# Attention and top-2 expert routing on one core: the running totals of the queues become the first column of the counts, and the reciprocals of the row sums move up on VectorE

## The chip, the cores and the metric

The kernel runs on one core of a Trainium2 chip. The metric is the device time of one execution in microseconds (us), the median of several executions. The engines are named TensorE (PE in the rows), VectorE (DVE), ScalarE (ACT), GpSimd (POOL) and SyncE (SP, which only issues transfers).

## The reference

The input is 32 batches of 256 tokens of 128 values. An attention layer (8 query heads in 2 groups, keys and values through 32 latent values) is followed by a layer norm, a mixing layer, a second norm, and a feed-forward layer of 8 experts of which each token uses its two likeliest.

```
scores = einsum(q, k) * scale;  probs = softmax(causal(scores))
x = layernorm(x + (probs @ v) @ wo)
res = x;  n = layer_norm(x, g1, be1);  x = res + n + (n @ mix_w + mix_b)
res = x;  n = layer_norm(x, g2, be2);  flat = n.reshape(-1, 128)
topw, topi = top_k(softmax(flat @ router_w), 2)
h = silu(einsum('td,edf->tef', flat, w1) + b1);  y = einsum('tef,efd->ted', h, w2) + b2
x = layernorm(x_before + res + einsum('te,ted->td', combine(topw, topi), y))
```

## The kernel before

**Stages.** First the attention stage: a software pipeline over the 32 batches, in which step `b` does the scores of batch `b`, the output projection of `b-2`, the first norm of `b-2`, the mixing of `b-3` and the router logits of `b-4`. Each token's row is also written to the queues of its two experts in device memory, by indirect transfers that GpSimd issues. After the last batch VectorE plans 72 blocks of 256 queue rows; the expert stage runs these, and a last stage adds the two results of each token and normalizes. The order of the work within a step is written out by hand for every engine; engines wait for one another by semaphores that count upwards.

**A step in two halves.** Each batch has two groups of heads. The scores of all heads of a group fill the same four banks of PSUM (`X`), so there is one set of scores at a time. In each half step TensorE writes scores (L664 to L674), VectorE takes the negated maxima (L1079, L1080) and subtracts them for half of the heads (L1089, L1091), ScalarE for the other half (L943), and only then may TensorE write the next scores (it waits for `sub_dve` and `sub_act`). A pair of steps has four half steps. They are named here by VectorE's part: **E1** (even step, group 1), **E2** (the group 0 of the next batch, still in the even step), **O1** and **O2** (the same of the odd step).

**What VectorE does besides.** Behind the subtraction of E1 and O1: the statistics of the second norm (L1122, L1125), then `latents` (L1104), which multiplies the attention output `ys` by the reciprocals of the row sums `rec_bc`, then part of the routing. Behind that of E2 and O2: second norm (L1136), first norm (L1149), router logits (L1114), first statistics (L1122, L1125), `reciprocals` (L1098), then again a part of the routing.

**The loop of the row sums.** SyncE writes the sums from `ys` to device memory (L380), reads them back spread over 128 partitions (L382), VectorE takes the reciprocals (L1098, it waits for `sums_in`), SyncE writes those (L385) and reads them back, each for 32 partitions, with four transfers (L390); they land in `rec_bc`, for which `latents` waits.

**The routing** of a pair of batches is the list `ROUTE` of 30 small operations, each one counted by the semaphore `r_dve`, and each waits for the one before it. Operations 0 and 1 stand in O2, 2 to 16 in the next E1, 17 to 19 in E2, 20 to 29 in O1. Behind operation 16 TensorE counts ranks with two small matmuls (`count_ranks`, L765 and L766) into the second half of the bank of the output projection (ring entry `wvo`). Ranks are copied out of PSUM (L1191), the counts are laid out by expert (L1193), the queues' totals so far (`base`) are added to the first column (L1194), a scan sums them up (L1196), `place` is rank plus total less count (L1199, L1200), and the last column becomes the next `base` (L1201).

**The ring of four banks.** All other products of TensorE share four banks in a fixed order (`RING`). The next user of the bank of `wvo` in half 1 is `queries` (L740) of the following step, that is, in O1. It waits until the readers of `wvo` are done; for an even batch one of these is the routing, by `r_dve` at 18, that is, until L1191 is done.

Of the kernel before, what the change touches and what calls it, by code (L numbers as in the profile page):

```python
# [10 lines left out]
ALU = mybir.AluOpType  # L11
# [3 lines left out]
P = 128  # L15
# [7 lines left out]
EXPERTS = 8  # L23
# [57 lines left out]
def build(nc, x, wq, wk_down, wv_down, wk_up, wv_up, wo, g1, be1, mix_w, mix_b, g2, be2, router_w, w1, b1, w2, b2, out):  # L81
    NB, T, D = x.shape
# [21 lines left out]
    with ExitStack() as ctx:  # L104


        stay, attention, setup = ctx.enter_context(ExitStack()), ExitStack(), ExitStack()

        def sb(name, shape, dt=F32, part=None):
            return (part or stay).enter_context(nc.sbuf_tensor(name, shape, dt))  # L110
# [6 lines left out]
        bank = [X[:, i] for i in range(4)] + R  # L117
# [83 lines left out]
        RT = 2 * QT  # L201
# [11 lines left out]
        top_w = sb("top_w", [P, 2, RT], part=attention)  # L213
        rank0 = sb("rank0", [P, RT], part=attention)
        rank1 = sb("rank1", [P, RT], part=attention)
        ranks = sb("ranks", [P, 2, RT, EXPERTS], part=attention)
        counts = sb("counts", [P, EXPERTS, RT], part=attention)
        totals = sb("totals", [P, EXPERTS, RT], part=attention)
        keep = sb("keep", [P, EXPERTS, RT], part=attention)
        base = sb("base", [P, EXPERTS], part=attention)  # L220
        place = sb("place", small, part=attention)
        picked = sb("picked", small, part=attention)
        slots = sb("slots", [P, 2, 2, RT], U32, part=attention)
# [5 lines left out]
        region = sb("region", [P, EXPERTS], part=attention)  # L229
# [70 lines left out]

        A_DVE, A_POOL, B_DVE, B_POOL = 5, 6, 6, 5

        R_DVE = 30
        FIN = 2 + 2 * RT
        QUEUED = 16 * 2 * RT
        PLAN = 15
# [11 lines left out]
        def readers(name, half, b):  # L318

            if name in ("f0", "f1", "f2"):  # L320
                return [(exp_done, b, 6, 3 * half + int(name[1]) + 1)]
            if name == "pv":
                return [(yl_read, b.shift(half - 1), 2, 2 - half)]
            sem, d, per, k = {
                "k": (k_read, 1, 1, 1), "q": (q_read, 1, 1, 1), "x2t": (x2t_read, -4, 1, 1),
                "ct": (ct_read, -3, 1, 1),
                "v": (v_read, 1, 1, 1), "m1": (b_dve, -3, B_DVE, 2), "xt": (xt_read, 2, 1, 1),
                "wvo": (a_dve, -2, A_DVE, 1)}[name]
            found = [(sem, b.shift(d), per, k)]
            if name == "v":  # L330
                found.append((lg_read, b.shift(-4), 1, 1))
            if name == "wvo" and b.parity == 0 and not late(b):
                found.append((r_dve, b.pair_shift(-3), R_DVE, 18))
            return found

        def ring(name, half, b):

            i = RING.index((name, half))
            return R[i % 4]
# [699 lines left out]
        def _(dve):  # L1039
            v = nc.vector  # L1040
            links = [0]

            def link(ins):

                links[0] += 1
                ins.then_inc(set_dve, 1)
                dve.wait_ge(set_dve, links[0])
# [20 lines left out]
            link(v.tensor_copy(rb[:], bank[6][:, P:P + EXPERTS]))  # L1068
            link(v.tensor_tensor(rgc[:], rg[:], bank[6][:, P + EXPERTS:P + 2 * EXPERTS], ALU.subtract))
            link(v.memset(keep[:, :, 0:1], 0.0))  # L1070
            link(v.tensor_copy(base[:], region[:]))
            assert links[0] == SET_DVE, links[0]

            def maxes(c, g):
# [8 lines left out]
            def subtract(c, g):  # L1083
                if not c.exists():
                    return
                n = SUB_DVE[g]
                wait(dve, max_done, c.n(2, g + 1))
                wait(dve, fill_done, c.n(6, 3 * g - 3))
                v.tensor_tensor(diff[:, g, 0:n, 0:T], X[:, 0:n, 0:T],  # L1089
                                negm[:, g, 1, 0:n].unsqueeze(2).broadcast_to([P, n, T]), ALU.add)  # L1090
                v.tensor_tensor(diff[:, g, 0:n, T:T + P], X[:, 0:n, T:T + P],  # L1091
                                negm[:, g, 0, 0:n].unsqueeze(2).broadcast_to([P, n, P]), ALU.add).then_inc(sub_dve, 1)

            def reciprocals(c):
                if c.exists():
                    wait(dve, sums_in, c.n(16, 16))
                    wait(dve, rec_out, c.n(16))
                    v.reciprocal(recips[:], sums[:]).then_inc(rec_done, 1)  # L1098
# [28 lines left out]
            def second_norm(c, b):  # L1127
                if c.exists():
                    wait(dve, m1_done, c.n(1, 1))
                    wait(dve, a_pool, c.n(A_POOL, 6))  # L1130
                    wait(dve, b_pool, c.n(B_POOL, -B_POOL))
                    wait(dve, x2t_done, c.n(1, -1))
                    wait(dve, z2_done, c.n(1, -1))
                    o = ring("m1", 1, b)
                    for t in range(QT):
                        v.scalar_tensor_tensor(x2[:, c.parity, t], o[:, t * P:(t + 1) * P], rs1[:, 1, t:t + 1], x1c[:, t],  # L1136
                                               ALU.mult, ALU.add).then_inc(b_dve, 1)
# [23 lines left out]
            def by_expert(t):  # L1161
                return t.rearrange("p t e -> p e t")
# [4 lines left out]
            def late_pair(q):  # L1167

                return isinstance(q.group, int) and 2 * q.off + 6 >= NB

            RANKS = ring("wvo", 1, Item(0, 0, NB))
            ROUTE = [
                lambda q: v.tensor_reduce(top_max[:], pair_logits, axis=AX.X, op=ALU.max),
                lambda q: v.tensor_tensor(shifted[:], pair_logits, over(top_max[:]), ALU.subtract),
# [13 lines left out]
                lambda q: v.tensor_reduce(rank1[:], equal[:], axis=AX.X, op=ALU.max),  # L1188
                lambda q: v.tensor_tensor(second_hot[:], down8, over(rank1[:]), ALU.is_equal),
                lambda q: v.tensor_tensor(both_hot[:], first_hot[:], second_hot[:], ALU.add),  # L1190
                lambda q: v.tensor_copy(ranks[:].rearrange("p n t e -> p (n t e)"),  # L1191
                                        (bank[1] if late_pair(q) else RANKS)[:, T:T + 2 * RT * EXPERTS]),
                lambda q: v.tensor_copy(counts[:], by_expert(ranks[:, 1])),  # L1193
                lambda q: v.tensor_tensor(counts[:, :, 0], counts[:, :, 0], base[:], ALU.add),  # L1194

                lambda q: v.tensor_tensor_scan(totals[:].rearrange("p e t -> p (e t)"),  # L1196
                                               keep[:].rearrange("p e t -> p (e t)"),
                                               counts[:].rearrange("p e t -> p (e t)"), 0.0, ALU.mult, ALU.add),
                lambda q: v.tensor_tensor(place[:], ranks[:, 0], totals[:].rearrange("p e t -> p t e"), ALU.add),  # L1199
                lambda q: v.tensor_tensor(place[:], place[:], ranks[:, 1], ALU.subtract),  # L1200
                lambda q: v.tensor_copy(base[:], totals[:, :, RT - 1]),  # L1201
                lambda q: v.tensor_tensor(picked[:], first_hot[:], place[:], ALU.mult),
                lambda q: v.tensor_reduce(slots[:, q.parity, 0], picked[:], axis=AX.X, op=ALU.add),
                lambda q: v.tensor_tensor(picked[:], second_hot[:], place[:], ALU.mult),
# [50 lines left out]
            def route(q, first, last):  # L1255

                if not q.exists():
                    return
                for k in range(first, last):
                    wait(dve, r_dve, q.n(R_DVE, k))  # L1260
                    if k == 0:
                        wait(dve, lg_read, q.n(2, 2))
                    if k == 2:
                        wait(dve, r_act, q.n(1, 1))
                    if k == 17:
                        wait(dve, r_pe, q.n(1, 1))
                    if k == 25:

                        wait(dve, queued[q.parity], q.uses(QUEUED) - QUEUED)
                    with nc.allow_low_precision(reason="rows of the queues are whole numbers below 2 ** 24"):  # L1270
                        ROUTE[k](q).then_inc(r_dve, 1)

            def step(b):
                even = b.parity == 0
                if late(b):
                    late_step(b)
                    return
                maxes(b, 1)
                subtract(b, 1)
                second_stats(b.shift(-4))  # L1280
                latents(b.shift(-2))
                if even:
                    route(b.pair_shift(-3), 2, 17)
                else:
                    route(b.pair_shift(-3), 20, R_DVE)

                maxes(b.shift(1), 0)
                subtract(b.shift(1), 0)
                second_norm(b.shift(-3), b)
                first_norm(b.shift(-2), b)  # L1290
                router(b.shift(-4), b)
                first_stats(b.shift(-2))
                reciprocals(b.shift(-1))
                if even:
                    route(b.shift(1).pair_shift(-3), 17, 20)
                else:
                    route(b.shift(1).pair_shift(-3), 0, 2)
# [6 lines left out]
            def plan(ins):  # L1304
                planned[0] += 1
                ins.then_inc(plan_dve, 1)
                dve.wait_ge(plan_dve, planned[0])

            dve.wait_ge(r_dve, R_DVE * NB // 2)
            plan(v.tensor_copy(pads_i[:], base[0:1, :]))  # L1310
            plan(v.scalar_tensor_tensor(amount[:], region[:], -1.0, base[:], ALU.mult, ALU.add))
            many = [P, EXPERTS, TOKENS // BLOCK]
            plan(v.tensor_tensor(filled[:], amount[:].unsqueeze(2).broadcast_to(many),
                                 steps_of[:].unsqueeze(1).broadcast_to(many), ALU.is_gt))
# [116 lines left out]
```

## Time and profile before

| what | value |
|---|---|
| median of 3 runs | 880.3 us (879.72 to 880.3) |
| the profiled execution's own time | 880.81 us |
| its span, first to last instruction | 879.1 us |
| busy, share of the span | TensorE 80%, VectorE 71%, ScalarE 60%, GpSimd 56% |
| attention stage | about 20 to 510 us of the span |
| expert stage, then last stage | about 545 to 795 us, then to 879 us |

A share over the whole span mixes stages with different limits; the attention stage, in which the change lies, has to be read by itself.

### The profile page before, as it was taken

How to read it: one execution, taken by the hardware profiler on the slowest of the kernel's cores; microseconds unless marked ns; L12 is line 12 of the kernel's file. 1: busy time of each engine (PE TensorE's matmuls, PEld its weight loads, DVE VectorE, ACT ScalarE, POOL GpSimd, SP SyncE). 2: the span in 40 equal slices, each digit the busy share in tenths (PEclk: the TensorE clock that was granted, in tenths of full speed). 3: DMA queues.
4: the chain of work that ended last, by engine and by line, in shares of the span. 5: the costliest groups of instructions: out<-in, count | busy, mean ns of one | idle time of the engine just before them, and what ended most of it. 6: DMA issues, size and time to landing. Idle time of an engine off the chain costs nothing.

```text
span 879.1 us, 28861 instructions
## 1 busy us (share of the span) xinstructions
PE 705.9 (80%) x8257; PEld 626.1 (71%) x8258; DVE 623.9 (71%) x2224; ACT 524.0 (60%) x1295; POOL 488.2 (56%) x715
## 2 busy tenths in 40 slices
PE   5799999998899999989896731999999999992000
PEld 4677877776787777777785730999999999992000
DVE  2347678887889888898877675667767767774564
ACT  1456776766677677767675130776767667660343
POOL 2002345766677777777667565355555555554544
PEclk9989999999999999999999555999999999996555
DMA  5002333412121211212121113222222222222564
GB/s 126 19 27 61 100 86 88 120 49 71 49 66 47 69 56 56 65 50 71 46 56 58 38 44 105 63 73 80 70 73 81 76 69 74 73 67 77 172 187 143
DMA packets 99787, 65.99 MB, mean 75 GB/s; under 512 B 20114, under 2 KB 90361, under 8 KB 99720
## 3 DMA queue, kind: packets, MB, share of 16 engines
q1 hardware_dynamic: 91016, 48.09, 20.2%
q0 software_dynamic: 8704, 17.06, 5.9%
q8 instruction: 35, 0.57, 0.3%
q14 instruction: 32, 0.26, 0.1%
HBM read 41.18 MB, written 24.97 MB: 75 GB/s over the span
## 4 chain that ended last, share of the span: by engine, by line
PE 43%; DVE 21%; issue 13%; DMA 11%; POOL 4%; SPq 4%; ACT 3%; DVEq 1%; POOLq 0%; ACTq 0%
PE bank L897 14%; DMA rec_bc<-recips_scratch 4%; PE scores L886 4%; PE scores L885 4%; PE scores L887 4%; DMA recips_scratch<-recips 3%; PE bank L689 3%; SPq L390 3%; DMA yv<-y_scratch 2%; DVE negm L1080 2%; PE bank L873 2%; PE scores L664 2%; PE bank L730 2%; PE bank L704 2%; POOL queue_scratch L517 2%
## 5 line engine op out<-in xcount | busy, mean ns | idle before, releaser
L591 POOL DMA_INDIRECT y_scratch<-yb,dest x144 | 140.1, 973 | 120.7 <-DVE gate_b L1360 94.4
L1013 ACT ACTIVATE hT<-scores,b_cur 128x256 f32<-128x256 f32 x288 | 113.2, 475 | 75.5 <-PE scores L887 75.5
L933 ACT ACTIVATE probsT<-bank 128x512 f32<-128x512 f32 x192 | 113.2, 608 | 50.6 <-PE bank L689 50.0
L897 PE MATMUL bank<-w_sb,hT 128*128 x1152 | 140.2, 275 | 0.0
L897 PEld LDWEIGHTS bank<-w_sb,hT 128*128 128x128 f32 x1152 | 134.2, 192 | 0.0
L689 PE MATMUL bank<-ident,diff 128*128 128x128 f32 x768 | 118.6, 285 | 1.2 <-ACT ys L959 1.2
L943 ACT ACTIVATE diff<-scores,negm 128x256 f32<-128x256 f32 (+1 forms) x256 | 87.0, 430 | 30.5 <-DVE negm L1080 30.0
L1079 DVE TENSOR_REDUCE negm<-scores 128x4 f32<-128x1024 f32 x64 | 78.1, 1221 | 33.1 <-PE scores L674 31.5
L689 PEld LDWEIGHTS bank<-ident,diff 128*128 128x128 f32 x768 | 85.2, 143 | 21.1 <-issue 13.1
L561 POOL TENSOR_TENSOR cen<-a_sb,mv 128x256 f32<-128x256 f32 x29 | 17.9, 616 | 129.7 <-DVE mv L1125 123.6
L885 PE MATMUL scores<-zT_hi,w_cur 128*128 128x256 f32 x288 | 87.7, 305 | 0.0
L886 PE MATMUL scores<-zT_lo,w_cur 128*128 128x256 f32 x288 | 81.8, 284 | 0.0
L887 PE MATMUL scores<-zT_hi,w_cur 128*128 128x256 f32 x288 | 81.4, 283 | 0.0
L517 POOL DMA_INDIRECT queue_scratch<-stage,slots x64 | 68.9, 1076 | 20.6 <-issue 20.6
L517 POOL DMA_INDIRECT queue_scratch<-rows_all,slots x64 | 65.9, 1030 | 22.3 <-issue 21.7
L664 PE MATMUL scores<-k_sb,q_sb 32*128 32x256 f32 x512 | 47.3, 437 | 34.8 <-ACT diff L943 33.6
L1366 DVE CAST w_cur<-w_sb 128x512 fp32r x72 | 32.6, 452 | 51.3 <-ACT hT L1013 26.6
L704 PE MATMUL bank<-probsT,v_sb 128*32 128x256 f32 (+1 forms) x1024 | 66.6, 332 | 1.0 <-DVE logits L1114 0.8
L708 PE MATMUL bank<-probsT,ones_col 128*32 128x256 f32 (+1 forms) x1024 | 65.0, 326 | 0.0
L1032 ACT ACTIVATE o_sb<-acc,nb,r 128x128 f32<-128x128 f32 x64 | 26.3, 482 | 56.1 <-POOL nb L610 56.1
L664 PEld LDWEIGHTS scores<-k_sb,q_sb 32*128 32x128 f32 x512 | 21.9, 188 | 47.9 <-issue 47.9
L959 ACT COPY ys<-bank 128x512 f32<-128x512 f32 x64 | 38.5, 601 | 29.1 <-PE bank L708 29.1
(206 smaller groups left out, 1785.2 us busy)
## 6 DMA issues: line engine op xcount, KB each, us to landing
xb<-queue_scratch SPq DMA_DIRECT2D x72, 132.0 KB, 2.2
rec_bc<-recips_scratch SPq DMA_DIRECT2D x128, 64.0 KB
yv<-y_scratch SPq DMA_DIRECT2D x32, 256.0 KB, 3.2
xq<-in_L_attn_x SPq DMA_DIRECT2D x32, 128.0 KB
xr<-in_L_attn_x SPq DMA_DIRECT2D x32, 128.0 KB
w_sb<-in_L_ffn_w SPq DMA_DIRECT2D x16, 256.0 KB, 3.0
out<-o_sb SPq DMA_DIRECT2D x16, 256.0 KB, 2.2
y_scratch<-yb,dest POOLq DMA_INDIRECT x144
```

The source lines that it names most:

```text
L517: pool.indirect_dma_start(out=queue_d, out_offset=bass.IndirectOffsetOnAxis(ap=slots[:, q.parity, k, t:t + 1], axis=0), in_=row, in_offset ...
L591: pool.indirect_dma_start(out=y_d, out_offset=bass.IndirectOffsetOnAxis(ap=dest[:, p, m:m + 1], axis=0), in_=yb[:, p, m, :], in_offset=Non ...
L664: mm(X[:, r, 0:T], q_sb[lat, p, g, P:T], k_sb[lat, p, g, :], start=True, stop=False, skip_group_check=True)
L689: ins = tr(o[:, r * P:(r + 1) * P], diff[:, g, r, at:at + P], ident[:])
L704: mm(o[LAT * r:LAT * (r + 1), at:T], v_sb[:, p, n, g, :], pt, start=first, stop=not first, skip_group_check=True)
L885: mm(o, hi, zT_hi[:, p], start=True, stop=False)
L886: mm(o, hi, zT_lo[:, p], start=False, stop=False)
L887: ins = mm(o, lo, zT_hi[:, p], start=False, stop=True)
L897: ins = mm(bank[4 + p][:, m * P:(m + 1) * P], hT[:, p, f, m * P:(m + 1) * P], w2_sb[:, bass.ds(e, 1), f, :].rearrange("p e d -> p (e d)"), ...
L933: nc.scalar.activation(probsT[:, g, f].rearrange("p r k -> p (r k)"), ring(f"f{f}", g, c)[:], ACT.Exp).then_inc(exp_done, 1)
L943: ins = nc.scalar.activation(diff[:, g, r, at:at + n], X[:, r, at:at + n], ACT.Identity, bias=negm[:, g, t, r:r + 1])
L1013: nc.scalar.activation(hT[:, p, f, :], bank[2 * p + f // 2][:, (f % 2) * BLOCK:(f % 2 + 1) * BLOCK], ACT.Silu, bias=b1_cur[:, p, f:f + 1]) ...
```

## The change

The arrays `counts`, `totals` and `keep` get a fifth column per expert in front, and the queues' totals so far live in it. A scan over five columns then gives, in columns 0 to 3, the total ahead of each tile (what the subtraction in L1200 gave before), and in column 4 the new total. The copy L1191, the addition L1194 and the subtraction L1200 are gone; the counts and `place` read the ranks in PSUM directly. `ROUTE` has 27 operations. The ranges of the half steps keep their numbers: 17 to 19 in E2 are now the counts, the scan and `place`. `queries` in O1 waits for `r_dve` at 20, that is, until `place` is done. In the normal step the reciprocals move from the end of E2 and O2 to directly behind the subtraction; the steps after the last batch keep their place for them.

```
-        ranks = sb("ranks", [P, 2, RT, EXPERTS], part=attention)
-        counts = sb("counts", [P, EXPERTS, RT], part=attention)
...
-        base = sb("base", [P, EXPERTS], part=attention)
+        counts = sb("counts", [P, EXPERTS, RT + 1], part=attention)
+        totals = sb("totals", [P, EXPERTS, RT + 1], part=attention)
+        keep = sb("keep", [P, EXPERTS, RT + 1], part=attention)
+        base = counts[:, :, 0]
...
-        R_DVE = 30
+        R_DVE = 27
...
-                found.append((r_dve, b.pair_shift(-3), R_DVE, 18))
+                found.append((r_dve, b.pair_shift(-3), R_DVE, 20))
...
+            def rank_of(q, n):
+
+                at = T + n * RT * EXPERTS
+                return (bank[1] if late_pair(q) else RANKS)[:, at:at + RT * EXPERTS].rearrange("p (t e) -> p t e", e=EXPERTS)
...
-                lambda q: v.tensor_copy(ranks[:].rearrange("p n t e -> p (n t e)"),
-                                        (bank[1] if late_pair(q) else RANKS)[:, T:T + 2 * RT * EXPERTS]),
-                lambda q: v.tensor_copy(counts[:], by_expert(ranks[:, 1])),
-                lambda q: v.tensor_tensor(counts[:, :, 0], counts[:, :, 0], base[:], ALU.add),
-
+                lambda q: v.tensor_copy(counts[:, :, 1:], by_expert(rank_of(q, 1))),
                 lambda q: v.tensor_tensor_scan(totals[:].rearrange("p e t -> p (e t)"),
...
-                lambda q: v.tensor_tensor(place[:], ranks[:, 0], totals[:].rearrange("p e t -> p t e"), ALU.add),
-                lambda q: v.tensor_tensor(place[:], place[:], ranks[:, 1], ALU.subtract),
-                lambda q: v.tensor_copy(base[:], totals[:, :, RT - 1]),
+                lambda q: v.tensor_tensor(place[:], rank_of(q, 0), totals[:, :, 0:RT].rearrange("p e t -> p t e"),
+                                          ALU.add),
+
+                lambda q: v.tensor_copy(base, totals[:, :, RT]),
...
-                    if k == 25:
+                    if k == 22:
...
                 subtract(b.shift(1), 0)
+                reciprocals(b.shift(-1))
                 second_norm(b.shift(-3), b)
...
                 first_stats(b.shift(-2))
-                reciprocals(b.shift(-1))
```

VectorE's instructions of half step E2, from its subtraction to the start of O1, before the change:

```order
L1091 TENSOR_TENSOR diff<-scores,negm 128x2x128
L1136 SCALAR_TENSOR_TENSOR x<-bank,rs,x1c 128x128 x2
L1149 TENSOR_TENSOR a_sb<-bank,xr 128x256
L1114 SCALAR_TENSOR_TENSOR logits<-bank,r,rb 128x8 x2
L1122 BN_STATS st<-a_sb 128x6 x2
L1125 BN_AGGR mv<-st 128x2 x2
L1098 RECIPROCAL recips<-sums 128x16
L1191 COPY ranks<-bank 128x64
L1193 COPY counts<-ranks 128x32
L1194 TENSOR_TENSOR counts<-counts,base 128x8
L1079 TENSOR_REDUCE negm<-scores 128x4
```

The same half step after the change (line numbers there are one or a few off):

```order
L1090 TENSOR_TENSOR diff<-scores,negm 128x2x128
L1097 RECIPROCAL recips<-sums 128x16
L1135 SCALAR_TENSOR_TENSOR x<-bank,rs,x1c 128x128 x2
L1148 TENSOR_TENSOR a_sb<-bank,xr 128x256
L1113 SCALAR_TENSOR_TENSOR logits<-bank,r,rb 128x8 x2
L1121 BN_STATS st<-a_sb 128x6 x2
L1124 BN_AGGR mv<-st 128x2 x2
L1196 COPY counts<-bank 128x8x4
L1197 SCALAR_TENSOR_TENSOR totals<-keep,counts 128x40
L1200 TENSOR_TENSOR place<-bank,totals 128x32
L1078 TENSOR_REDUCE negm<-scores 128x4
```

The reciprocals have moved ahead of five groups of work; the scan and `place` have come in from O1. In O1, VectorE's work behind `latents` before the change:

```order
L1104 TENSOR_TENSOR ylT<-rec_bc,ys 128x512
L1196 SCALAR_TENSOR_TENSOR totals<-keep,counts 128x32
L1199 TENSOR_TENSOR place<-ranks,totals 128x32
L1200 TENSOR_TENSOR place<-place,ranks 128x32
L1201 COPY base<-totals 128x8
L1202 TENSOR_TENSOR picked<-first_hot,place 128x32
```

And after it:

```order
L1103 TENSOR_TENSOR ylT<-rec_bc,ys 128x512
L1203 COPY counts<-totals 128x8
L1204 TENSOR_TENSOR picked<-first_hot,place 128x32
```

Three operations have left this place; two of them went to E2, one is gone. The other engines keep their instructions and their order.

## Rows read from the trace of the kernel before

**Rows 1.** Busy time by stretch: start:end, length, busy of each engine, granted clock.

```profile
120.00:300.00 180.00, 164.54 (x2336) 135.88 (x2339) 151.34 (x477) 124.15 (x306) 118.76 (x186) 0.98 0.24 69
300.00:480.00 180.00, 163.72 (x2362) 134.64 (x2352) 153.71 (x494) 125.26 (x309) 127.68 (x198) 0.99 0.20 58
```

**Rows 2.** Timeline of VectorE, one pair: start, duration, what, idle before it.

```profile
263.97 1.23 DVE L1079 TENSOR_REDUCE negm<-scores 128x4 f32<-128x1024 f32 x1
...
266.86 0.60 DVE L1136 SCALAR_TENSOR_TENSOR x<-bank,rs,x1c 128x128 f32<-128x128 f32 x2
...
268.84 0.25 DVE L1098 RECIPROCAL recips<-sums 128x16 f32<-128x16 f32 x1
269.15 0.23 DVE L1191 COPY ranks<-bank 128x64 f32<-128x64 f32 x1
...
270.59 1.21 DVE L1079 TENSOR_REDUCE negm<-scores 128x4 f32<-128x1024 f32 x1
...
277.70 1.23 DVE L1079 TENSOR_REDUCE negm<-scores 128x4 f32<-128x1024 f32 x1
...
283.11 1.23 DVE L1079 TENSOR_REDUCE negm<-scores 128x4 f32<-128x1024 f32 x1
...
287.75 0.84 DVE L1104 TENSOR_TENSOR ylT<-rec_bc,ys 128x512 f32<-128x512 f32 x1 [0.87 <-DMA rec_bc<-recips_scratch]
...
291.79 1.23 DVE L1079 TENSOR_REDUCE negm<-scores 128x4 f32<-128x1024 f32 x1
```

**Rows 3.** Timeline of TensorE, the same pair: starts of scores and one `queries`.

```profile
259.73 0.71 PE L664 MATMUL scores<-k_sb,q_sb 32*128 32x256 f32 x8
...
267.33 0.71 PE L664 MATMUL scores<-k_sb,q_sb 32*128 32x256 f32 x8 [0.92 <-ACT diff L943]
...
269.67 1.03 PE L740 MATMUL bank<-xT,absq 128*128 128x256 f32 x4
...
273.94 0.71 PE L664 MATMUL scores<-k_sb,q_sb 32*128 32x256 f32 x8 [0.34 <-ACT diff L943]
...
281.06 0.71 PE L664 MATMUL scores<-k_sb,q_sb 32*128 32x256 f32 x8 [0.57 <-ACT diff L943]
...
287.25 0.71 PE L664 MATMUL scores<-k_sb,q_sb 32*128 32x256 f32 x8
```

**Rows 4.** Waits from 120 to 480 us: total us, times, longest.

```profile
POOL cen L561 <- DVE mv L1125: 38.2, 18, 7.8
...
PE scores L664 <- ACT diff L943: 26.6, 29, 1.9
DVE ylT L1104 <- DMA rec_bc<-recips_scratch: 23.5, 18, 3.2
```

**Rows 5.** Timeline of VectorE: first and last E1 of twelve pairs.

```profile
110.39 1.22 DVE L1079 TENSOR_REDUCE negm<-scores 128x4 f32<-128x1024 f32 x1
...
451.53 1.22 DVE L1079 TENSOR_REDUCE negm<-scores 128x4 f32<-128x1024 f32 x1
```

**Rows 6.** Groups by line on VectorE, 120 to 480 us: busy us, mean ns, idle before.

```profile
L1193 DVE COPY counts<-ranks 128x32 f32<-128x32 f32 x13 | 8.0, 618 | 0.4
L1194 DVE TENSOR_TENSOR counts<-counts,base 128x8 f32<-128x8 f32 x13 | 6.5, 501 | 0.4
```

**Rows 7.** Timeline of VectorE after the last batch, the same addition as L1194.

```profile
490.69 0.17 DVE L1194 TENSOR_TENSOR counts<-counts,base 128x8 f32<-128x8 f32 x1
```

**Rows 8.** Timeline of GpSimd behind the statistics of E2.

```profile
269.35 0.61 POOL L561 TENSOR_TENSOR cen<-a_sb,mv 128x256 f32<-128x256 f32 x1
269.92 0.72 POOL L565 TENSOR_TENSOR x<-x 128x256 f32 x1
```

**Rows 9.** Timeline of SyncE, half step O2, weights being loaded.

```profile
162.64 0.33 SPq L382 DMA_DIRECT2D sums<-sums_scratch  x1
```

**Rows 10.** Timeline of VectorE, same half step: second norm.

```profile
163.99 0.60 DVE L1136 SCALAR_TENSOR_TENSOR x<-bank,rs,x1c 128x128 f32<-128x128 f32 x2
```

**Rows 11.** Page, transfers: a read of device memory, KB each, us to landing.

```profile
xb<-queue_scratch SPq DMA_DIRECT2D x72, 132.0 KB, 2.2
```

More of the change, by code:

```diff
@@ L215, in build @@
         rank1 = sb("rank1", [P, RT], part=attention)
-        ranks = sb("ranks", [P, 2, RT, EXPERTS], part=attention)
-        counts = sb("counts", [P, EXPERTS, RT], part=attention)
-        totals = sb("totals", [P, EXPERTS, RT], part=attention)
-        keep = sb("keep", [P, EXPERTS, RT], part=attention)
-        base = sb("base", [P, EXPERTS], part=attention)
+        counts = sb("counts", [P, EXPERTS, RT + 1], part=attention)
+        totals = sb("totals", [P, EXPERTS, RT + 1], part=attention)
+        keep = sb("keep", [P, EXPERTS, RT + 1], part=attention)
+        base = counts[:, :, 0]
         place = sb("place", small, part=attention)
@@ L1070, in _ @@
             link(v.memset(keep[:, :, 0:1], 0.0))
-            link(v.tensor_copy(base[:], region[:]))
+            link(v.tensor_copy(base, region[:]))
             assert links[0] == SET_DVE, links[0]
@@ L1309, in _ @@
             dve.wait_ge(r_dve, R_DVE * NB // 2)
-            plan(v.tensor_copy(pads_i[:], base[0:1, :]))
-            plan(v.scalar_tensor_tensor(amount[:], region[:], -1.0, base[:], ALU.mult, ALU.add))
+            plan(v.tensor_copy(pads_i[:], counts[0:1, :, 0]))
+            plan(v.scalar_tensor_tensor(amount[:], region[:], -1.0, base, ALU.mult, ALU.add))
             many = [P, EXPERTS, TOKENS // BLOCK]
```

## The prediction

> **What bounds the kernel now.** The change lies in the attention stage, so I read the busy times of that stage first. Over 120 to 480 us TensorE is busy 328 of 360 us and VectorE 305 [rows 1]. Neither share says who waits for whom, so the second view is the list of waits. TensorE stood 26.6 us in front of its scores for ScalarE's part of the subtraction, and VectorE 23.5 us in front of `latents` for the reciprocals to land in `rec_bc` [rows 4]. ScalarE itself can subtract only when VectorE has the maxima, so behind TensorE's wait stands VectorE.
>
> The two timelines of one pair show it by starts. VectorE begins its maxima at 263.97, 270.59, 277.70, 283.11 and 291.79; there is no wait in front of any of them [rows 2]. TensorE begins the matching scores at 259.73, 267.33, 273.94, 281.06 and 287.25 [rows 3]. So scores start 4.24, 3.26, 3.76, 2.05 and 4.54 us ahead of their maxima, though they take about 1.3 us: they lie ready, and VectorE comes late. After maxima begin, the next scores start 3.36 us later three times (267.33 less 263.97, 273.94 less 270.59, 281.06 less 277.70), each with an idle time of TensorE ahead: the next scores follow VectorE. Only the last start, 287.25, follows TensorE's own work.
>
> The pair takes VectorE 291.79 less 263.97 = 27.82 us, of which 0.87 is the wait for `rec_bc` [rows 2]: 26.95 us of work with its small gaps. TensorE's own work in the four half steps is 6.68, 6.27, 6.55 and 6.19 (each difference of starts less the idle time printed in front of the later one), together 25.69 us [rows 3]. VectorE is the bound, by some 1.3 us a pair, and TensorE is next.
>
> The mean pair is slower than this one: from 110.39 to 451.53 there are twelve pairs in 341.14 us, 28.43 us each [rows 5]. The difference is longer waits for `rec_bc` (up to 3.2 us, [rows 4]) and stretches in which TensorE's granted clock is at the lower level, 1.2 GHz: means of 0.98 and 0.99 over 180 us each [rows 1] make 7.2 and 3.6 us at half clock.
>
> **The change, part by part.** *Fewer operations.* L1191 is replaced by one copy from PSUM with half of its elements; I cost it at L1191's own 0.23 us [rows 2]. L1193, L1194 and L1200 go: 618 and 501 ns by their means [rows 6], 0.2 us for L1200 (between the 0.23 of L1191 and the 0.17 of the small addition, [rows 2, 7]), and three gaps of some 40 ns (an estimate from the starts and durations in [rows 2], 269.15 less 268.84 less 0.25 = 0.06 at most). Together 1.4 us a pair. The scan and `place` move from O1 to E2 at equal cost; eight elements more in the scan I cost at nothing, since 64 elements in L1191 and 8 in the small addition differ by 0.06 us [rows 2, 7].
>
> L1193 and L1194 are long for 32 and 8 elements a partition. The same addition takes 0.17 us after the last batch [rows 7], and in the steady pair they run while GpSimd's two tensor operations do, from 269.35 to 270.64 [rows 8], ending just ahead of 270.59. So their time is mostly waiting for GpSimd, and it goes with them only if nothing else is caught in the same place.
>
> The Trainium skill ("SBUF — State Buffer", section "Who interferes with whom") says that VectorE and GpSimd share a pair of ports, which a copy from SBUF to SBUF in its two-port mode takes, and whose read side an instruction with two SBUF inputs takes against a GpSimd instruction that reads SBUF. By that rule the new copy from PSUM is free of it, and the scan, which now follows it with two SBUF inputs, is not; that is the third rival below.
>
> *Reciprocals earlier.* They move from 268.84 to where L1136 now starts, 266.86: 1.98 us earlier [rows 2]. All that hangs behind them (SyncE's write, four reads, landing, then `latents`) comes as much earlier, while VectorE's work between the reciprocals and `latents` changes from O1's side by the 0.7 us saved. A wait of 0.87 us goes entirely; of the longest, 3.2 us, something over 1 us stays. The 23.5 us were in 18 waits [rows 4], 1.3 us on average, so nearly all goes: on average 1.9 us a pair. What the reciprocals pass now waits behind them: second norm, first norm, logits, statistics. They start only when the sums have landed. In the weight-loading steps the read of the sums is issued at 162.64 and the new place is at 163.99 [rows 9, 10], 1.35 us later. The trace has no landing time for this read; the bounds are nothing (landed within 1.35 us) and about 0.9 us of standing (if it takes the 2.2 us of the nearest read with a time, [rows 11], which is larger). I take 0.4 us in the ten half steps of that stretch, of which TensorE's slack hides half: 2 us in all.
>
> *The bank held longer.* `queries` in O1 start 2.34 us after the scores (269.67 less 267.33, [rows 3]) and need the bank. It came free when L1191 ended, at 269.38; now it comes free when `place` ends, which is where the maxima of O1 start. With the present distance between scores and maxima of O1, 3.26 us, TensorE would stand about 1 us there. As VectorE speeds up that distance falls. Working round the pair with the new lengths (VectorE 7.8, 5.9, 6.4, 5.4; TensorE 6.2, 6.7, 6.3, 6.55) and VectorE's E2 held by the first norm's input at the end of TensorE's half step, it settles at about 2.5 us, so 0.3 us a pair is lost. Ends: 0 and 1.0.
>
> **The sum.** VectorE's pair goes to 26.95 less 1.4 = 25.5 us, under TensorE's 25.7. So TensorE becomes the bound, at 25.7, plus 0.3 for the bank, plus 0.2 for ScalarE's subtraction, which in E2 and O2 comes behind its copy of the values: 26.2. GpSimd stays below that: it waited 38.2 us for VectorE's statistics in 360 us or 12.7 pairs [rows 4], 3.0 us a pair, so its own work is 28.4 less 3.0 = 25.4 us. The lower clock costs TensorE half of 10.8 us [rows 1], 0.4 a pair, now in full; 0.15 I leave for long landings. A mean pair of 26.75 us against 28.43 saves 1.68, times twelve 20.2 us. After the last batch the routing of two pairs lies on the path with three operations of 0.2 us less each: 1.3 us. Against these stand the 2 us for the sums. Ahead of 110 us TensorE does not wait for VectorE, and I cost the change there at nothing. The expert stage and the last one are untouched. The profiled execution took 880.8 us in all (span 879.1): less 19.5 it takes 861.3. The median of the runs is 0.5 lower, so the forecast is 861.
>
> **The rivals.**
>
> *The bank stays late* (chance 0.22). VectorE keeps its distance of 3.3 us in O1, since E1 with its 15 routing operations is long, and TensorE stands 1.0 us at `queries` in every pair, with ScalarE's copies behind it. For it: `place` is the last of E2, so the release is tied to O1's start. Against: a TensorE that is the bound shrinks the distance. 0.7 us more in twelve pairs: 869.
>
> *The gain is larger* (0.08). The bank costs nothing and landings no longer show: 25.9 plus the clock, 0.45 less in twelve pairs: 855.
>
> *The scan meets GpSimd* (0.08). It starts some 0.26 us behind the statistics' end, GpSimd's L561 0.4 to 0.5 behind it (269.35 against 268.84, [rows 2, 8]); caught, it waits up to 0.6 us, and the bank with it. 0.5 us a pair: 867. The rule on the shared ports named above gives just this.
>
> *The sums come late everywhere* (0.07 for a part, 0.04 for no change, 0.06 for slower). With the reciprocals directly behind the subtraction, VectorE stands for a landing and everything behind it is late, the norm's statistics for GpSimd first. Each half step E2 and O2 can lose 0.8 us before the gain of 1.68 a pair is gone; that is when the read lands over 1.6 us behind the new place, or some 3 us after its issue by [rows 9, 10]. At 1.1 us in each of 24 half steps it would be 24 × 1.1 = 26 us against 19.5 gained: 887. At a third of it the time is 870. Against it: only the weight-loading steps show so small a margin, and the earlier reciprocals let SyncE get to the next sums earlier too.
>
> **How the numbers follow.** The forecast has a chance of 0.45, with a range of its own of 857 to 866. A measurement of this kernel can tell about 0.2%, 1.8 us, from no change. The range 854 to 872 takes in the forecast, the first three rivals and a part of the last, and leaves out nearly 0.2. Faster: 0.45 + 0.22 + 0.08 + 0.08 + 0.07 = 0.90; same 0.04; slower 0.06.
>
> **What the profile after would show.** Right: twelve pairs from E1 to E1 in about 321 us; waits of `ylT` for `rec_bc` in 120 to 480 us down from 23.5 to under 5; TensorE's wait for `diff` down from 26.6 to under 10; the new counts copy near 0.23 us. The distance of O1's maxima behind their scores near 2.5 us, and a wait of TensorE at `queries` near 0.3. Wrong: a wait of `recips` for `sums` of over 5 us in total, a wait of `queries` for `place` near 1 us a pair, a scan of over 0.4 us, or GpSimd without idle time ahead of `cen`.

## The result and the profile after

| | before | after |
|---|---|---|
| median | 880.3 us | 849.22 us (848.03 to 850.69, 4 runs) |
| ratio, 95% interval | | 0.9653 (0.9627 to 0.9678) |
| profiled execution, span | 880.81, 879.1 us | 850.69, 848.9 us |

The kernel is 31 us faster, where 19.5 were forecast: 849.2 lies below the range of 854 to 872. The sign and the place came as forecast, and the waits that were to go did go. Sizes in the sum were off by 10.7 us of span, and what bounds the kernel afterwards was read wrongly: in two thirds of the pairs it is GpSimd.

The same stretches by busy time, with VectorE's, ScalarE's and GpSimd's behind TensorE's two columns, and the granted clock as the third number from the end (answers to [rows 1]):

```profile
120.00:300.00 180.00, 176.84 (x2595) 145.80 (x2594) 163.59 (x504) 136.64 (x337) 131.27 (x205) 1.00 0.28 76
300.00:440.00 140.00, 135.95 (x1976) 112.29 (x1976) 127.84 (x392) 105.48 (x262) 106.42 (x166) 1.00 0.22 62
```

TensorE is busy 98% and 97% of the time, against 91% before, and its clock is at its upper level, 2.4 GHz, all through. The waits from 120 to 440 us, total, times and longest (to [rows 4]):

```profile
POOL cen L560 <- DVE mv L1124: 12.1, 3, 6.0
ACT diff L942 <- DVE negm L1079: 5.6, 9, 1.2
POOL cen L560 <- POOL stage L505: 5.1, 8, 0.7
PE scores L663 <- ACT diff L942: 5.1, 9, 0.8
PEld bank L739 <- DVE place L1200: 1.7, 8, 0.2
DVE ylT L1103 <- DMA rec_bc<-recips_scratch: 0.2, 1, 0.2
```

The wait for `rec_bc` is gone (23.5 us in a stretch of 360 us before), TensorE's wait for the subtraction fell from 26.6 to 5.1 us, and the wait of `queries` for `place` is 0.2 us in eight pairs. GpSimd, which waited 38.2 us in those 360 us, waits for VectorE three times only, and not once from 185 to 395 us. From 120 to 440 us alone, the kernel before had 19.7 us of the wait for `rec_bc`, 25.2 of TensorE's and 34.4 of GpSimd's. Two of GpSimd's starts of `cen` in the changed kernel show it: behind the statistics of E2 it goes from its transfers to `cen` without a pause, and behind those of O2 with one of 0.6 us, in which it waits for its own copy (L505):

```profile
253.14 0.97 POOL L516 DMA_INDIRECT queue_scratch<-stage,slots  x1 [0.30 <-issue]
254.12 0.63 POOL L560 TENSOR_TENSOR cen<-a_sb,mv 128x256 f32<-128x256 f32 x1
...
265.30 0.63 POOL L505 COPY stage<-rows_all 128x528 f32 x1
266.53 0.61 POOL L560 TENSOR_TENSOR cen<-a_sb,mv 128x256 f32<-128x256 f32 x1 [0.60 <-POOL stage L505]
```

One looped pair of VectorE, with what became long in it (to [rows 2]):

```profile
239.48 1.21 DVE L1078 TENSOR_REDUCE negm<-scores 128x4 f32<-128x1024 f32 x1
...
244.70 0.63 DVE L1184 TENSOR_TENSOR equal<-gate,top_w 128x32 f32<-128x32 f32 x1
...
247.56 1.22 DVE L1078 TENSOR_REDUCE negm<-scores 128x4 f32<-128x1024 f32 x1
...
252.27 0.25 DVE L1124 BATCH_NORM_AGGREGATE mv<-st 128x2 f32<-128x6 f32 x2 [0.15 <-DVE st L1121]
252.48 0.19 DVE L1196 COPY counts<-bank 128x32 f32<-128x32 f32 x1
252.71 0.24 DVE L1197 TENSOR_TENSOR_SCAN totals<-keep,counts 128x40 f32<-128x40 f32 x1
252.98 0.21 DVE L1200 TENSOR_TENSOR place<-bank,totals 128x32 f32<-128x32 f32 x1
253.15 1.23 DVE L1078 TENSOR_REDUCE negm<-scores 128x4 f32<-128x1024 f32 x1
...
257.61 0.62 DVE L1204 TENSOR_TENSOR picked<-first_hot,place 128x32 f32<-128x32 f32 x1
...
258.59 0.55 DVE L1206 TENSOR_TENSOR picked<-second_hot,place 128x32 f32<-128x32 f32 x1
...
260.04 1.23 DVE L1078 TENSOR_REDUCE negm<-scores 128x4 f32<-128x1024 f32 x1
...
265.34 0.66 DVE L1179 TENSOR_TENSOR shifted<-logits,top_max 128x32 f32<-128x32 f32 x1
265.92 1.21 DVE L1078 TENSOR_REDUCE negm<-scores 128x4 f32<-128x1024 f32 x1
```

The pair takes 265.92 less 239.48 = 26.44 us. The copy, the scan and `place` take 0.19, 0.24 and 0.21 us in the place where the three operations took 1.44. But L1184, L1204, L1206 and L1179 take 0.55 to 0.66 us; like operations beside them take 0.19. GpSimd's `cen` starts at 254.12, 1.6 us behind the statistics' end at 252.52, where it had started 0.5 us behind it: GpSimd's tensor operations now lie beside other instructions of VectorE, and those with two inputs in SBUF are the long ones. The Trainium skill ("SBUF — State Buffer", section "Who interferes with whom") has a rule that gives this: a VectorE instruction with two inputs in SBUF contends with a GpSimd instruction that reads SBUF, since its second input comes through the read side that both share. The trace agrees, L1204 ending at 258.23, 0.05 us behind GpSimd's L571 (257.57 to 258.18):

```profile
257.57 0.61 POOL L571 TENSOR_TENSOR x<-cen,rs 128x256 f32<-128x256 f32 x1 [0.34 <-POOL rs L526]
```

TensorE in the same pair (to [rows 3]):

```profile
243.46 0.71 PE L663 MATMUL scores<-k_sb,q_sb 32*128 32x256 f32 x8
...
250.92 0.71 PE L663 MATMUL scores<-k_sb,q_sb 32*128 32x256 f32 x8 [0.77 <-ACT diff L942]
...
253.26 1.11 PE L739 MATMUL bank<-xT,absq 128*128 128x256 f32 x4
...
257.20 0.71 PE L663 MATMUL scores<-k_sb,q_sb 32*128 32x256 f32 x8
```

In O1 the maxima start 253.15 less 250.92 = 2.23 us behind the scores (3.26 before).

The twelve pairs from E1 to E1 (to [rows 5]):

```profile
108.71 1.22 DVE L1078 TENSOR_REDUCE negm<-scores 128x4 f32<-128x1024 f32 x1
...
422.95 1.22 DVE L1078 TENSOR_REDUCE negm<-scores 128x4 f32<-128x1024 f32 x1
```

That is 314.24 us, 26.19 a pair, against 341.14. Of the 30.2 us of span, 26.9 are here, 1.7 ahead of the first E1 (110.39 less 108.71), and 1.6 behind the last one.

### The profile page after: what moved, and what is told of

It is laid out like the page before. It is cut to its first block, busy times and chain, and to the rows that moved or that the text cites. A ratio compares the mean times of both kernels' runs of the same rounds, so it can differ in the third digit from the quotient of the medians.

```text
span 848.9 us, 28789 instructions
## 1 busy us (share of the span) xinstructions
PE 697.8 (82%) x8257; PEld 619.4 (73%) x8258; DVE 620.4 (73%) x2176; ACT 523.2 (62%) x1295; POOL 489.6 (58%) x715
## 4 chain that ended last, share of the span: by engine, by line
PE 45%; POOL 21%; issue 16%; DVE 8%; DMA 4%; ACT 3%; POOLq 2%; SPq 1%; DVEq 1%; ACTq 0%
PE bank L896 14%; POOL queue_scratch L516 6%; PE scores L884 4%; PE bank L688 4%; PE scores L885 4%; PE scores L886 4%; POOL rs L526 3%; DMA yv<-y_scratch 2%; PE bank L703 2%; PE scores L663 2%; PE bank L872 2%; POOL r L534 2%; PE bank L707 2%; POOL x L571 2%; PE bank L729 2%
## 5 line engine op out<-in xcount | busy, mean ns | idle before, releaser
L516 POOL DMA_INDIRECT queue_scratch<-stage,slots x64 | 65.6, 1025 | 20.6 <-issue 20.6
L884 PEld LDWEIGHTS scores<-zT_hi,w_cur 128*128 128x128 f32 x288 | 54.8, 190 | 1.0 <-issue 0.6
```

What stands on the lines that cost most here:

```text
L516: pool.indirect_dma_start(out=queue_d, out_offset=bass.IndirectOffsetOnAxis(ap=slots[:, q.parity, k, t:t + 1], axis=0), in_=row, in_offset ...
L884: mm(o, hi, zT_hi[:, p], start=True, stop=False)
```

## The experiments

Where "twelve pairs" is said below, it is the difference of the starts of the same two E1 maxima as above, in the profile of that kernel. Each group of kernels had its own runs of the kernel before: medians 879.21 (first), 879.41 (second) and 876.94 us (third).

**The two parts alone.** The routing part is the changed kernel with the old place of the reciprocals:

```
-                reciprocals(b.shift(-1))
                 second_norm(b.shift(-3), b)
...
                 first_stats(b.shift(-2))
+                reciprocals(b.shift(-1))
```

> The routing part alone: the changed kernel with the reciprocals at their old place, behind the first statistics. Theory A (two savings on VectorE that need each other only where the reciprocals land late): 1.4 us a pair less work, but latents then waits longer for rec_bc in O1, where the distance from reciprocals to latents shrinks by the same; net 1.0 us in each of twelve pairs and 1.3 us after the last batch, 867 us, and the wait of ylT for rec_bc stays at 20 us or grows. Rival B (the row sums' loop is the whole bound, routing work is hidden behind it): under 4 us gained, 877 or more. The clock: if TensorE's stretches at 1.2 GHz between 70 and 450 us come from its idle times, two or three of them stay here, since TensorE still idles over 1.5 us in some half steps.

Measured: 869.76 us, ratio 0.9907 (0.9877 to 0.9938), twelve pairs 335.19 us. The waits of this kernel from 120 to 440 us:

```profile
DVE ylT L1103 <- DMA rec_bc<-recips_scratch: 30.0, 23, 3.4
ACT diff L942 <- DVE negm L1079: 17.7, 12, 3.4
PE scores L663 <- ACT diff L942: 13.0, 12, 1.9
```

The other part is the kernel before with the opposite edit:

> The reciprocals' move alone, with the routing of before (30 operations, bank released behind the copy of the ranks). Theory A: the wait for rec_bc is gone (23.5 us to under 5) and VectorE's work is as before, 26.95 us a pair, so twelve pairs take 323 to 326 us instead of 341 and the kernel 863. Rival B (loop of the row sums is the whole bound): nearly all of the 31 us, 852. If the surplus over the forecast comes from the clock, the stretches at 1.2 GHz between 70 and 450 us are fewer than three here.

Measured: 856.69 us, ratio 0.9750 (0.9695 to 0.9804), twelve pairs 321.36 us. Its waits:

```profile
PE scores L664 <- ACT diff L943: 12.9, 19, 1.0
DVE ylT L1104 <- DMA rec_bc<-recips_scratch: 3.0, 6, 0.8
```

Theory A held for both in kind: the routing part gives 9.4 us and its wait for `rec_bc` grows (30.0 against 19.7 us in the same stretch before), and the reciprocals give 22.5. Together that is 31.9 us, beside the 31.1 of the change; in the twelve pairs it is 6.0 and 19.8, 25.7 beside 26.9. The move alone gave 6 us more than its 863, and its profile has no stretch at the lower clock in the pairs.

The routing part gave half of the 12 us expected in the pairs. It has more of the lower clock than the kernel before: three stretches, 17 us in all between 170 and 240 us, where the kernel before has 6.8 us. The granted clock of 0.94 shows them:

```profile
150.00:290.00 140.00, 131.19 (x1798) 108.00 (x1790) 108.94 (x349) 95.03 (x237) 95.75 (x148) 0.94 0.24 67
```

The three pairs that hold them, the third to the fifth, took 91.0 us against 89.4 before; the other nine took 7.5 us less than before, 0.84 a pair, near the 1.0 expected. That the clock is the reason is not shown by itself.

**The kernel before, again.**

> The kernel before, profiled a second time. It tells which of its features repeat. Theory C (the three stretches at 1.2 GHz between 170 and 440 us belong to the kernel, with its idle times of TensorE): two to four such stretches again, at much the same steps, and the first E1 of the twelve pairs at about 110 us. Rival D (they come and go by chance): none, or in other steps, and a run without them is 3 to 5 us shorter.

Measured: 878.79 us, ratio 0.9988 (0.9954 to 1.0022); the first E1 at 107.01 us, twelve pairs 341.51 us. Its profile has one stretch at the lower clock in the pairs, 6.8 us long, where the first profile has three of 3.4 us. Neither theory fits as stated: such a stretch came again, but not in the same steps; and with less time at the lower clock the twelve pairs were as long. Pair by pair, the four that held such a stretch in one of the two profiles and not in the other were longer with it, by 0.1, 0.5, 1.0 and 1.3 us; but the second pair, which holds none in either, differs by 0.7.

**What bounds the changed kernel.** Less work for GpSimd. This kernel leaves out the mixing bias for 120 of the 128 columns, so its output is not the reference's:

```
-                    pool.tensor_tensor(x1c[:], x1[:], c1[:].unsqueeze(1).broadcast_to([P, QT, D]),
+                    pool.tensor_tensor(x1c[:, :, 0:8], x1[:, :, 0:8], c1[:, 0:8].unsqueeze(1).broadcast_to([P, QT, 8]),
```

> The changed kernel in which GpSimd adds c1 to x1 on 8 of 128 columns only (L574), so 0.5 us less of GpSimd in each step, about 1.0 us a pair; the mixing bias is left out for the other columns. Theory E (in the looped steps GpSimd, busy without a gap, is the bound of the changed kernel, through work it holds up on VectorE): looped pairs fall from 26.4 us to TensorE's 25.7, in eight pairs 5 to 6 us, 844. Rival F (TensorE alone is the bound): at most 1 us, 848 to 849.

Measured: 844.82 us, ratio 0.9625 (0.9583 to 0.9667), which does not stand apart from the changed kernel's in the whole. Twelve pairs take 310.81 us, against 314.24, 314.05 and 314.36 in three profiles of the changed kernel: 3.4 us less, of the 5 to 6 expected. The eight pairs of the loop take 26.0 us in the mean, against 26.4, where 25.7 was expected. L574 fell from 767 to 283 ns in the mean.

More work for GpSimd, one addition behind `x1c`, whose result nothing uses:

```
+                    pool.tensor_tensor(idle_out[:], x1[:], c1[:].unsqueeze(1).broadcast_to([P, QT, D]), ALU.add)
```

> The changed kernel with one more GpSimd addition of 256 elements a partition (0.7 us with its gap) behind x1c in each step, its result used nowhere. Theory E (GpSimd bounds the looped pairs): all of it shows, 1.4 us in each of eight looped pairs and part of it in the others, where GpSimd had up to 0.7 us of room, 11 to 16 us, 860 to 865. Rival F (GpSimd only brushes against the others, through instructions of VectorE that it holds up): under 5 us, 849 to 854.

Measured: 868.19 us, ratio 0.9886 (0.9841 to 0.9931), twelve pairs 329.99 us: 15.6 us more than the changed kernel in the same group. It adds 17.5 us in twelve pairs (L577, 24 steps of 0.73 us). The first two pairs take 25.88 and 25.77 us, nearly as without it (25.88 and 25.68). Of the 15.6 us, 14.4 lie in the eight pairs of the loop, where the additions take 11.7: there more than their own time is paid, and VectorE now waits for GpSimd:

```profile
L577 POOL TENSOR_TENSOR idle_out<-x,c 128x256 f32<-128x256 f32 x23 | 16.7, 727 | 0.0
DVE logits L1115 <- POOL r L535: 10.3, 8, 1.7
```

The copy of the rows moved from GpSimd to ScalarE:

```
-                pool.tensor_copy(stage[:, q.parity], rows_all[:, bass.ds(q.n(RT), RT), :]).then_inc(r_pool, 1)
...
+                q = b.pair_shift(-4)
+                if q.exists() and b.parity == 0 and not isinstance(q.group, int):
+                    wait(act, r_dve, q.n(R_DVE, R_DVE))
+                    wait(act, z2_done, q.n(2, 2))
+                    cp(stage[:, q.parity], rows_all[:, bass.ds(q.n(RT), RT), :]).then_inc(r_pool, 1)
                 exps(b, 0, 0)
```

> The changed kernel with GpSimd's copy of a pair's rows into stage done by ScalarE, in the idle time of 0.8 us ahead of its first exponential of the even step. It takes 0.64 us and the 0.6 us wait behind it off GpSimd in the eight looped pairs. Theory E (GpSimd is the bound of the looped pairs, 26.4 us): they fall to 25.7 to 25.9 us, 5 us in all, 844. Rival F (TensorE alone bounds): no change, or ScalarE's added work shows as up to 0.5 us a pair, 849 to 853.

Measured: 846.98 us, ratio 0.9644 (0.9618 to 0.9669); the changed kernel in the same group (below) 847.22. Twelve pairs 313.02 us. No gain: GpSimd's `cen` stands behind the fetch in its queue, and the fetch now waits for ScalarE:

```profile
POOL cen L559 <- ACT stage L965: 7.4, 8, 1.1
```

The work left GpSimd, but a wait of 0.9 us a pair stands in place of 0.64 us of work and 0.6 of wait. So this run took little off GpSimd and does not decide between E and F.

Less work for VectorE in the changed kernel:

```
-                lambda q: v.tensor_tensor(picked[:], first_hot[:], place[:], ALU.mult),
-                lambda q: v.tensor_reduce(slots[:, q.parity, 0], picked[:], axis=AX.X, op=ALU.add),
-                lambda q: v.tensor_tensor(picked[:], second_hot[:], place[:], ALU.mult),
-                lambda q: v.tensor_reduce(slots[:, q.parity, 1], picked[:], axis=AX.X, op=ALU.add),
+                lambda q: v.tensor_tensor(picked[:], hots[:], place[:].unsqueeze(1).broadcast_to([P, 2, RT, EXPERTS]),
+                                          ALU.mult),
+                lambda q: v.tensor_reduce(slots[:, q.parity], picked[:], axis=AX.X, op=ALU.add),
```

> The changed kernel with the two products picked and the two sums into slots of a pair done as one each, on twice the elements: 25 operations in the routing, some 0.4 us less on VectorE a pair, in O1, more where the second product was held up to 0.55 to 0.62 us. Theory A (VectorE is still on the path, a put-back copy of 0.26 us cost 0.45 us a pair and 2.1 us of idle reduction 1.73): 0.4 to 0.7 us a pair, 5 to 8 us in twelve, 841 to 844. Rival E (GpSimd's own length of 26.4 us a pair is the bound of the looped pairs): they stay at 26.4 and the whole gains under 2 us.

Measured: 845.34 us (844.78 to 846.66), ratio 0.9633 (0.9599 to 0.9666), beside 848.32 (846.29 to 852.47), ratio 0.9670 (0.9632 to 0.9708), of the changed kernel in the same group. It has the lower median of the two, but the intervals overlap. Twelve pairs take 314.43 us: nothing was gained in them, and rival E is right here. Of the 3.1 us by which its profiled span is shorter, 1.5 lie ahead of the first E1, where the starts scatter. What VectorE saved in the pairs it partly stands for GpSimd's `r`, a wait that the changed kernel does not have:

```profile
DVE x L1135 <- POOL r L534: 2.3, 6, 0.5
```

More work for VectorE, first the copy out of PSUM put back:

```
+                lambda q: v.tensor_copy(ranks[:].rearrange("p n t e -> p (n t e)"),
+                                        (bank[1] if late_pair(q) else RANKS)[:, T:T + 2 * RT * EXPERTS]),
...
-                found.append((r_dve, b.pair_shift(-3), R_DVE, 20))
+                found.append((r_dve, b.pair_shift(-3), R_DVE, 18))
...
+                return ranks[:, n]
```

> The changed kernel with the copy of the ranks out of PSUM put back (one operation of 0.23 us more on VectorE a pair, 28 in the routing), and with it the early release of the bank for queries. Theory G (the late release costs TensorE 0.3 us or more a pair): 4 us faster, 845. Theory H (the release costs nothing, since queries wait 0.2 us at most in 8 pairs): no change or up to 2 us slower, 849 to 851.

Measured: 852.74 us, ratio 0.9698 (0.9677 to 0.9718), beside 847.22, ratio 0.9634 (0.9611 to 0.9657), of the changed kernel: 5.5 us slower. Twelve pairs 319.48 us, 0.45 more a pair for one operation of 0.2 us. The edit does more than add it: with `ranks` back in SBUF, `place` has two inputs there, and beside GpSimd's `cen` it takes 521 ns where it took 207 from PSUM:

```profile
L1203 DVE TENSOR_TENSOR place<-ranks,totals 128x32 f32<-128x32 f32 x12 | 6.3, 521 | 0.6 <-DVE totals L1200 0.2
```

The 0.21 us of the copy and these 0.31 us, 0.52 together, account for the 0.45. Theory G's 4 us did not come; H had the sign, and a third of the size. The early release by itself is not tried here, since the edit costs VectorE half a microsecond for it; what speaks against G is the wait of 0.2 us itself.

Then a reduction ahead of `latents`, in the even steps (2.25 us as measured, where 2.1 was expected):

```
+                if even and b.pair_shift(-3).exists():
+                    v.tensor_reduce(idle_out[:], idle_in[:].unsqueeze(1).broadcast_to([P, 2, 1024]), axis=AX.X, op=ALU.max)
                 latents(b.shift(-2))
```

> The changed kernel with one reduction over 2048 elements (about 2.1 us) put ahead of latents in every even step that has routing, thirteen pairs; its result is used nowhere. Theory A (VectorE is close to the bound): the slack of VectorE in a pair is what the looped pairs' 26.4 us leave over its work, 0.5 us or less, so 1.6 to 2.1 us a pair comes back, 870 to 876 us, TensorE idles again in front of its scores, and if theory C holds, stretches at 1.2 GHz come back between 150 and 440 us. Rival (TensorE or GpSimd has the bound and VectorE over 1 us of slack): under 14 us slower, below 863.

Measured: 870.32 us, ratio 0.9908 (0.9877 to 0.9938), twelve pairs 334.81 us, 1.73 more a pair. So VectorE has about 0.5 us of room a pair. TensorE's wait came back, and its clock too fell twice for 3.4 us within the pairs. The two pairs in which it fell took 29.28 and 29.25 us, the six others of the loop 27.67 to 28.05; without that the room would come out larger.

```profile
PE scores L665 <- ACT diff L944: 20.6, 12, 1.9
```

**The changed kernel, twice more,** as the neighbour of each group:

> The changed kernel again, beside the three others of this group. 849 us, twelve pairs 314 us, and no stretch at 1.2 GHz between 70 and 440 us if that follows from TensorE hardly idling (theory C); by chance alone (rival D) one or more may show.

> The changed kernel once more, as the one that the two others of this group are compared with: 847 to 850 us, twelve pairs 314 us; the start of the first of the twelve pairs anywhere between 104.7 and 110.4 us, as in the runs so far, if that start has nothing to do with the change.

Measured: 847.22 us and 848.32 us; twelve pairs 314.05 and 314.36 us; the first E1 at 105.52 and 106.27 us; in both no stretch at the lower clock within the pairs.

## Why the prediction was wrong in size, step by step

**What bounds the kernel before:** right. VectorE came late in every half step, for its own work and for `rec_bc`. The two parts alone confirm it: either one shortens the pairs.

**Fewer operations:** right in size. The three operations at the end of E2 took 0.19 + 0.24 + 0.21 us, forecast 0.75 with gaps, and the scan did not meet GpSimd (the third rival): it ended ahead of `cen`. The part alone gave 9.4 us, 6.0 of them in the twelve pairs.

**Reciprocals earlier:** right in kind, too small by the landings. I left 0.15 us a pair, 1.8 in twelve, for waits that would stay; 0.2 us stayed in all of 320 us in the first profile. The third profile of the changed kernel has 2.7 us of them and pairs as long, so this term is not told apart from nothing.

**The bank held longer:** right in kind. The distance in O1 settled at 2.23 us where I had 2.5, and the wait was 0.2 us where I had 0.3, in the eight pairs of the loop only.

**The sums arriving late:** wrong, the term was 2 us. In the changed kernel the only wait for `sums` from 110 to 450 us is this one, behind the twelve pairs:

```profile
443.68 0.25 DVE L1097 RECIPROCAL recips<-sums 128x16 f32<-128x16 f32 x1 [0.56 <-DMA sums<-sums_scratch]
```

The read was issued at 442.01, so it was there 1.67 us later; another that VectorE waited for, at 79.80, took 2.38 us from its issue. In the half step where I had read 1.35 us from issue to new place, the changed kernel has 1.73 (155.22 to 156.95), the shortest distance of all in the twelve pairs, and no wait. The read had more time than its margin of before showed, since SyncE reached it earlier as well: the argument that I had set against the rival held for my own term too.

**The clock:** wrong, and the largest miss. I carried the 10.8 us at 1.2 GHz over to the changed kernel and charged TensorE half of them, 0.4 us a pair or 4.8 us. The changed kernel's clock was at 2.4 GHz through all twelve pairs, in three profiles of three, so the term was nothing. It was the carrying over that failed rather than the half: in the padded kernel the two pairs with 3.4 us at the lower clock were 1.2 to 1.6 us longer than the others of the loop, and half of 3.4 is 1.7. What the lower clock cost the kernel before is not settled: a second profile of it with 6.8 us at that level in place of 10.2 had pairs as long.

**The sum:** the mean pair was forecast at 26.75 us and took 26.19: 0.56 us, of which 0.4 is the clock's term and 0.15 the landings'. Twelve pairs make 6.7 us. With 2 us for the sums, 1.7 us ahead of the first E1 where I had nothing, and 0.3 us behind the last, that is the 10.7 us. The 1.7 us are not the change's by any run: the first E1 lies between 104.7 and 110.4 us over all profiles, and at 107.0 us in the second profile of the kernel before.

**The new bound:** half right, though the sum does not show it. TensorE bounds the first pairs after the change; the first two take 25.9 and 25.7 us. In the eight pairs of the loop it is 26.4 us, where I let GpSimd stay below at 25.4. That number was a mean over the looped pairs and the written-out ones. Of these the first has no transfers to the queues (they start at 143.58 us in the kernel before), and only the looped ones copy a pair's rows into `stage`, with 1.2 us a pair for the copy and the wait behind it. Read in the loop of the kernel before alone, 195 to 415 us, GpSimd waited 19.2 us for the statistics, 2.5 a pair of 28.4, which leaves 25.9, already above TensorE's 25.7. In them GpSimd has no time left, which is one of the signs that the prediction had named for being wrong. That it is on the path is shown: 15.6 us for one more addition a step, 3.4 back for a shorter one, nothing for less work on VectorE. The chain of work that ended last says the same: GpSimd has 21% of the span in it and VectorE 8%, where they had 4% and 21% before. VectorE is close behind it. It too waits for no other engine in the loop of the changed kernel, since GpSimd's operations stretch its own; with less work of its own it waits for GpSimd, and with 2.25 us more it pays for all but about 0.5.

So the rest of the sum was met by luck. Without the clock and the landings it says 26.2 us, and the mean pair took 26.19. But the four pairs outside the loop took 25.8 us in the mean, without most of the 0.5 us that I had added for the bank and for ScalarE, and the eight of the loop took 26.4 for GpSimd, which I had put at 25.4. The two misses cancel in the mean.

## What to carry to other kernels

A cost that the profile of before shows for an engine that waits, as a low clock, need not stay when the waits go; give it both ends, nothing and all, instead of a middle in the sum. An engine's own time a step is to be read apart for the looped steps and the ones written out, if the code differs: the mean over both hid that GpSimd had nothing to spare. And where a wait can be shortened by starting its chain earlier, what feeds the chain starts earlier too, so margins read from the old trace are too small.

## What the runs showed of the hardware

TensorE's clock fell to 1.2 GHz within the pairs in the profiles of four kernel runs, the two of before, the routing part alone and the padded one, where TensorE had waited 25.2, 26.1, 13.0 and 20.6 us for the subtraction between 120 and 440 us, with single waits of 1.9 us. In the nine other profiles it did not; there the waits were 12.9 us or less and, singly, 1.7 or less. Two runs raised the waits of the changed kernel (5.1 us) and left TensorE's work as it was: in the padded one (20.6 us) the clock fell twice, in the one with more work for GpSimd (12.9 us) it did not. That is one profile each, so it is a tendency and not a shown cause.

A VectorE operation of 0.17 to 0.19 us takes 0.55 to 0.66 in the pair shown where it meets a GpSimd operation, and 0.89 once just before it (L1179 at 238.67, beside GpSimd's copy L505), and removing it does not end the meeting: GpSimd's operations moved on to four others (L1179, L1184, L1204, L1206), and VectorE's busy time over the whole fell by only 3.5 us (623.9 to 620.4) though 48 operations had gone.
